# Gathers of a deformable convolution: GpSimd held by PE's turns instead of its own pauses, and fewer signals from VectorE

## The chip, the cores and the metric

One Trainium2 chip; the program runs on one core. The metric is the device time of one execution in microseconds (us). Engines are named as the profile names them: PE (TensorE), DVE (VectorE), ACT (ScalarE), POOL (GpSimd), SP (SyncE).

## What is computed

x has the shape (4, 128, 48, 48), in float32. Two residual layers follow each other, each on the group-normalised input (32 groups):

```python
x = x + _L0_conv_ref(_gn(x), ...)   # deformable 3x3 convolution, batch norm, relu
x = x + _L1_conv_ref(_gn(x), ...)   # plain 3x3 convolution with a bias
```

The first layer sets the time. An ordinary 3x3 convolution gives 27 channels for each pixel: for each of nine taps a shift in y, a shift in x and a mask. Each tap then reads its image at a shifted, fractional place:

```python
y0 = floor(py); x0 = floor(px); ly = py - y0; lx = px - x0
return corner(y0i, x0i, (1 - ly) * (1 - lx)) + corner(y0i, x0i + 1, (1 - ly) * lx) \
     + corner(y0i + 1, x0i, ly * (1 - lx)) + corner(y0i + 1, x0i + 1, ly * lx)
```

The four corners of each place are weighted, summed, multiplied by the mask, and the nine taps are contracted over 128 channels with the weights of the convolution.

## The kernel before, in words

**Units, items, chunks.** The 9216 pixels are cut into 24 chunks of 384 pixels, a chunk into three tiles of 128. A unit is one tap of one tile: 128 pixels, whose four corners (4 x 128 channels each) are fetched by one gather from a table in DRAM into `g`, a pixel to a partition. An item is three units: a tap of all three tiles, nine items to a chunk (in the first and the last chunk an item holds three taps of one tile; the last chunk has ten items). There are 648 units and 217 items. `g` holds one chunk.

**An item's way through the engines**, each of which works its instructions off in the order of the program:

- POOL issues its three gathers (L357). It waits for the chunk's indices (`idx_ready`) and, from the second chunk on, for the additions that last read the same place of `g`.
- ACT scales corner 0 by its weight into the PSUM bank `PA` (`scale_item`, L617), when the gathers have landed and the additions of the item before the last are done.
- DVE adds the other three corners in three rounds (`lerp_item`, L841), two into `PA`, the third into `acc`.
- PE turns the sums from pixels on partitions to channels on partitions (`turn_item`, L463), when the additions are done and ACT has copied the item before the last out of `TP`.
- ACT copies the turned item to `cols` (`copy_cols`, L596). It does so three items late: after scaling item k it copies item k-3 (in the first and the last chunk one item late).
- PE contracts it into `CO` (`conv_item`, L452), two items late (there one).

**Work for the chunks that follow** stands between the items in each engine's program. PE takes the offset convolution of later chunks in pieces (L412), the last tap of chunk c+1 ahead of the turn of item 0 of chunk c. ACT copies that result (`copy_offsets`, L571) after the scaling of item 1; PE turns it (L421); DVE makes indices and weights of chunk c+1 from it (`indices`, L777 to L813) after the additions of item 2; ACT makes the mask (L577). PE turns the sums of validity of chunk c+1 (`turn_v`, L427) after item 6, and ACT copies them (`copy_v`, L588) after scaling item 7.

**Signals.** Engines wait on semaphores that count. Each of DVE's nine additions of an item counts `lerped` up by one, and each addition of the second and third round waits for the addition on the same unit one round before. Each scaling counts `scaled`. Each step of `indices` counts `index_step`, 15 a chunk, and waits for an earlier one. Each gather counts 16 up on the semaphore of its item, but for the pauses: in every third item the second gather counts on `paused`, and POOL waits for it right after it has issued the third:

```python
).then_inc(paused if n == PAUSE_UNIT and pauses_to(c, i) else gathered[i], 16)
if pauses_to(c, i):
    pl.wait_ge(paused, 16 * pauses_to(c, i))
```

After the last chunk come the batch norm, the relu and the second layer, which the change leaves as they are.

Of the kernel before, what the change touches and what calls it, by code (L numbers as in the profile page):

```python
# [6 lines left out]
ALU = mybir.AluOpType  # L7
ACT = mybir.ActivationFunctionType

P = 128  # L10
# [16 lines left out]
RSTEPS = 4 + 2 * NEWTON  # L27
LERPS = 3 * TILES

STEPS = 15  # L30
SHORT_STEPS = 12

BY_TILE = (0, ALL - 1)

# [1 line left out]
LAST_SETS = ((0, 1, 2), (3, 4, 5), (6, 7), (8,))  # L36

TILE_ROWS = 3
LERP = 3

PAUSE_EVERY, PAUSE_UNIT = 3, 1

SUMS, TURNS = 5, 3

# [48 lines left out]
    return sum(len(items(i)) for i in range(c))  # L93


def pauses_to(c, i):

    n = first_item(c) + i + 1
    return n // PAUSE_EVERY if n % PAUSE_EVERY == 0 and n < first_item(ALL) - 1 else 0


def units_before(c, i):

    return c * TAPS * TILES + sum(len(units) for units in items(c)[:i])


def all_items():
    return [(c, i) for c in range(ALL) for i in range(len(items(c)))]

# [10 lines left out]

def pos_step(part):

    return (SHORT_STEPS + (part - 1) * STEPS if part else 0) + 2


def landed(c, i):

    return 16 * sum(len(items(e)[i]) - (1 if pauses_to(e, i) else 0) for e in range(c + 1) if i < len(items(e)))

BANDS = 4  # L130
BR = H // BANDS
# [12 lines left out]
def build(nc, x_d, tab_d, woff_d, wconv_d, w1_d, boff_d, par_d, grid_d, out_d):  # L144

    with ExitStack() as ctx:
# [94 lines left out]
        v_ready = sem("v_ready")  # L241
        v_turned = sem("v_turned")
        v_copied = sem("v_copied")
        paused = sem("paused")
# [80 lines left out]
        def _(pl):  # L325
# [62 lines left out]
        def _(pe):  # L388
# [161 lines left out]
        def _(act):  # L550
# [57 lines left out]
            def scale_item(c, i):  # L608
                s = first_item(c) + i
                act.wait_ge(gathered[i], landed(c, i))  # L610
                if pauses_to(c, i):
                    act.wait_ge(paused, 16 * pauses_to(c, i))
                if s > 1:

                    act.wait_ge(lerped, (units_before(c, i - 1) if i else units_before(c - 1, len(items(c - 1)) - 1)) * LERP)
                for n, (k, t) in enumerate(items(c)[i]):
                    nc.scalar.activation(PA[s % 2][:, n * P:(n + 1) * P], g[:, k, t, 0, :], ACT.Copy,  # L617
                                         scale=wt[:, c % 2, 0, t, k:k + 1]).then_inc(scaled, 1)
# [85 lines left out]
        def _(dve):  # L704
# [53 lines left out]
                stats_done[0] += CHUNKS  # L758
                aggregate(CHUNKS)

            steps = [0]

            def indices(c, part, lo=0, hi=TILES):
                def step(ins):
                    steps[0] += 1
                    ins.then_inc(index_step, 1)
                    dve.wait_ge(index_step, steps[0])

                assert steps[0] + 2 == pos_step(part)
                s = steps[0]  # L770
# [3 lines left out]
                mv_y, mv_x = less_frac[:, n, 0:9], less_frac[:, n, 9:18]  # L774

                dve.wait_ge(om_turned, part + 1)
                nc.vector.scalar_tensor_tensor(low[:, n], ot[:, n, 0:18], -0.5, grid[:, j, n], ALU.add, ALU.add).then_inc(index_step, 1)  # L777
# [4 lines left out]
                nc.vector.tensor_scalar(pos[:, n], pos[:, n], -1.0, float(H), ALU.max, ALU.min).then_inc(index_step, 1)  # L782
                dve.wait_ge(index_step, s + 3)
                nc.vector.tensor_scalar(row[:, n], low[:, n, 0:9], -ROUND, float(SIDE), ALU.add, ALU.mult).then_inc(index_step, 1)
                dve.wait_ge(index_step, s + 5)
                nc.vector.scalar_tensor_tensor(idx[:, c % 2, n], low[:, n, 9:18], float(b * TABLE + SIDE + 1) - ROUND, row[:, n], ALU.add, ALU.add).then_inc(idx_ready, 1)
                nc.vector.scalar_tensor_tensor(less_frac[:, n], low[:, n], -ROUND, pos[:, n], ALU.add, ALU.subtract).then_inc(index_step, 1)
                steps[0] = s + 6
                dve.wait_ge(index_step, s + 6)
                step(nc.vector.tensor_scalar(rest[:, n], less_frac[:, n], 1.0, None, ALU.add))  # L790
                dve.wait_ge(mask_ready, part + 1)
                nc.vector.tensor_tensor(my[:, 0, n], mask[:, n], rest[:, n, 0:9], ALU.mult).then_inc(index_step, 1)
                steps[0] += 1
                step(nc.vector.scalar_tensor_tensor(my[:, 1, n], mask[:, n], -1.0, mv_y, ALU.mult, ALU.mult))
                for q in range(4):
                    if q % 2:
                        last = nc.vector.scalar_tensor_tensor(wt[:, c % 2, q, n], my[:, q // 2, n], -1.0, mv_x, ALU.mult, ALU.mult)
                    else:
                        last = nc.vector.tensor_tensor(wt[:, c % 2, q, n], my[:, q // 2, n], rest[:, n, 9:18], ALU.mult)
                    if q < 3:  # L800
                        last.then_inc(index_step, 1)
                        steps[0] += 1
                last.then_inc(wt_ready, 1)
                if hi < TILES:
                    return


                step(nc.vector.tensor_scalar(edge[:], pos[:], -1.0, float(H), ALU.mult, ALU.add))
                step(nc.vector.scalar_tensor_tensor(inside[:], pos[:], 1.0, edge[:], ALU.add, ALU.min))
                step(nc.vector.scalar_tensor_tensor(vm[:], inside[:, :, 0:9], 1.0, mask[:], ALU.min, ALU.mult))  # L810
                if c:
                    dve.wait_ge(v_turned, c)
                nc.vector.scalar_tensor_tensor(vsum[:], inside[:, :, 9:18], 1.0, vm[:], ALU.min, ALU.mult).then_inc(v_ready, 1)  # L813

            def tile_statistics(t):
                dve.wait_ge(out_copied, ALL + t)
# [8 lines left out]
            def lerp_item(c, i):  # L825
                units = items(c)[i]
                s = first_item(c) + i
                done = units_before(c, i)
                dve.wait_ge(gathered[i], landed(c, i))
                if pauses_to(c, i):  # L830
                    dve.wait_ge(paused, 16 * pauses_to(c, i))

                dve.wait_ge(scaled, done + len(units))
                for q in range(1, 4):
                    for n, (k, t) in enumerate(units):
                        if q > 1:
                            dve.wait_ge(lerped, done * LERP + (q - 2) * len(units) + n + 1)
                        if q == 3 and n == 0 and s >= SUMS:
                            dve.wait_ge(turned, s - SUMS + 1)
                        a = PA[s % 2][:, n * P:(n + 1) * P]  # L840
                        nc.vector.scalar_tensor_tensor(acc[:, s % SUMS, n, :] if q == 3 else a, g[:, k, t, q, :],  # L841
                                                       wt[:, c % 2, q, t, k:k + 1], a, ALU.mult, ALU.add).then_inc(lerped, 1)

            statistics(0)
            deviation(0)
# [151 lines left out]
```

## Time and profile before

| what | value |
|---|---|
| median of 3 runs | 1211.45 us (1196.14 to 1214.2) |
| the profiled execution | 1200.35 us |
| its span, first to last instruction | 1198.6 us |
| busy: PE, DVE, POOL, ACT | 62%, 57%, 56%, 31% of the span |
| granted PE clock, mean share | 0.737 |
| gathers | 648, 169.91 MB of 181.50 MB moved |
| mean DMA rate over the span | 151 GB/s |

The profile shows one execution. A row of the timeline gives the start of an instruction, how long it took, its engine and line, what it writes and reads, and in brackets how long its engine had been idle before it and whose signal ended that. "issue" there means that no signal was found that ended the wait, "remote" that the signal's sender was not found. A matmul's end is modelled, so what follows a PE instruction is read from its start, its time and the start of the one who waited.

### The profile page before, as it was taken

Reading aid. Unit: us, or ns where it says so; the run is one execution under the profiler, and the core shown is the slowest. Engines: PE = TensorE matmul, PEld = TensorE weight load, DVE = VectorE, ACT = ScalarE, POOL = GpSimd, SP = SyncE. Lnnn points to the kernel's source line nnn. Section 1 sums busy time; section 2 is a strip of 40 time slices with the busy share of each in tenths; the row PEclk is TensorE's granted clock in tenths of the full one; section 3 lists DMA queues with packets and bytes.
Section 4 is the critical chain, followed back from the end, with each engine's and each line's share of the span. In section 5 each row is a group of like instructions: output and inputs, shape, how many; then the busy total and the mean of one; then the engine's idle time right before and its main releaser. Section 6 shows DMA issues by size and latency. Waiting matters only on the chain.

```text
span 1198.6 us, 10642 instructions
## 1 busy us (share of the span) xinstructions
PE 741.8 (62%) x2380; PEld 353.6 (29%) x2380; DVE 683.3 (57%) x2662; ACT 372.3 (31%) x1026; POOL 669.1 (56%) x731
## 2 busy tenths in 40 slices
PE   6544566457546646656635646756647656557999
PEld 4321222122212212212212212322212222246776
DVE  3454656438647646647536645646637655765764
ACT  3222223415313322433323323433323323444230
POOL 4566565564665655556556555556555656264552
PEclk9676667678668676686677776686677767667999
DMA  7556464464665565555555555555555656360111
GB/s 286 158 159 191 136 192 140 141 193 121 189 183 149 166 174 158 143 173 158 148 167 159 148 167 159 148 167 161 149 164 159 182 146 190 88 184 6 45 50 60
DMA packets 55971, 181.50 MB, mean 151 GB/s; under 512 B 10980, under 2 KB 11492, under 8 KB 55524
## 3 DMA queue, kind: packets, MB, share of 16 engines
q0 software_dynamic: 51840, 169.91, 49.1%
q1 hardware_dynamic: 3780, 10.32, 2.3%
q10 hardware_dynamic: 288, 0.59, 0.1%
q8 instruction: 20, 0.33, 0.1%
q14 instruction: 43, 0.35, 0.1%
HBM read 176.06 MB, written 4.72 MB: 151 GB/s over the span
## 4 chain that ended last, share of the span: by engine, by line
PE 27%; another core or an unknown queue 26%; DVE 19%; issue 17%; ACT 10%; POOL 1%; DMA 1%; ACTq 0%; DVEq 0%; POOLq 0%
DVE PA L841 11%; ACT PA L617 6%; PE CO L452 6%; PE OMT L412 5%; PE TP L463 5%; DVE acc L841 5%; ACT cols L596 2%; PE TP L535 2%; PE PA L535 2%; PE CO L535 2%; PE OMT L535 1%; PE CO L438 1%; PE VU L535 1%; DMA g<-corner_table,idx 1%
## 5 line engine op out<-in xcount | busy, mean ns | idle before, releaser
L357 POOL DMA_INDIRECT g<-corner_table,idx x648 | 613.2, 946 | 460.2 <-issue 306.7
L841 DVE SCALAR_TENSOR_TENSOR PA<-g,wt,PA 128x128 f32<-128x128 f32 x1296 | 359.3, 349 | 379.4 <-ACT PA L617 220.3
L463 PE MATMUL TP<-ident,acc 128*128 128x128 f32 x648 | 152.6, 358 | 431.0 <-DVE PA L841 216.1
L463 PEld LDWEIGHTS TP<-ident,acc 128*128 128x128 f32 x648 | 87.6, 176 | 585.3 <-DVE PA L841 273.0
L452 PE MATMUL CO<-cols,wcs 128*128 128x384 f32 (+1 forms) x504 | 243.7, 589 | 7.6 <-issue 7.3
L617 ACT ACTIVATE PA<-g,wt 128x128 f32<-128x128 f32 x648 | 203.3, 353 | 144.3 <-DVE acc L841 70.8
L412 PE MATMUL OMT<-xn,woff 128*27 128x384 f32 (+2 forms) x450 | 217.4, 599 | 1.2 <-ACT mask L577 0.7
L841 DVE SCALAR_TENSOR_TENSOR acc<-g,wt,PA 128x128 f32<-128x128 f32 x648 | 188.8, 341 | 23.5 <-DVE acc L841 14.4
L596 ACT ACTIVATE cols<-TP 128x384 f32<-128x384 f32 (+1 forms) x217 | 102.0, 470 | 101.3 <-remote 56.7
L452 PEld LDWEIGHTS CO<-cols,wcs 128*128 128x128 f32 x504 | 101.0, 257 | 33.5 <-issue 31.6
L588 ACT ACTIVATE vt<-VU 9x384 f32<-9x384 f32 x24 | 11.5, 480 | 252.5 <-remote 226.5
L412 PEld LDWEIGHTS OMT<-xn,woff 128*27 128x27 f32 x450 | 40.4, 119 | 138.2 <-issue 134.5
L303 POOL TENSOR_TENSOR g<-xn 128x288 f32<-128x288 f32 (+1 forms) x60 | 42.0, 736 | 34.1 <-ACT xn L692 33.0
L571 ACT ACTIVATE om<-OMT,boff 27x384 f32<-27x384 f32 (+2 forms) x25 | 14.0, 558 | 123.1 <-remote 111.0
L438 PE MATMUL CO<-vt,ut 9*128 9x384 f32 (+1 forms) x56 | 39.2, 798 | 0.0
L577 ACT ACTIVATE mask<-OMT 128x27 f32<-128x27 f32 (+2 forms) x25 | 4.8, 193 | 79.3 <-DVE pos L778 58.9
L777 DVE SCALAR_TENSOR_TENSOR low<-OMT,grid 128x54 f32<-128x54 f32 (+2 forms) x25 | 5.3, 211 | 30.2 <-PE OMT L421 16.7
L295 POOL TENSOR_TENSOR x<-x,o 128x576 f32<-128x576 f32 x8 | 11.5, 1459 | 13.4 <-ACT o L680 13.3
L581 ACT ACTIVATE std<-OMT,eps 128x1 f32<-128x1 f32 x4 | 1.0, 261 | 52.9 <-PE OMT L395 52.9
L427 PE MATMUL VU<-ident,vsum 128*9 128x128 f32 x72 | 14.2, 315 | 4.1 <-issue 4.1
L535 PE MATMUL OMT<-g,w 128*128 128x288 f32 x48 | 14.6, 444 | 2.2 <-DVE g L303 2.2
L438 PEld LDWEIGHTS CO<-vt,ut 9*128 9x128 f32 x56 | 13.1, 289 | 8.6 <-issue 8.6
(125 smaller groups left out, 507.9 us busy)
## 6 DMA issues: line engine op xcount, KB each, us to landing
g<-corner_table,idx POOLq DMA_INDIRECT x648
out_dram<-x SPq DMA_DIRECT2D x16, 288.0 KB, 2.1
x<-x_dram SPq DMA_DIRECT2D x3, 1152.0 KB, 7.4
wconv<-wconv_dram SPq DMA_DIRECT2D x1, 576.0 KB, 5.3
w<-w_dram SPq DMA_DIRECT2D x1, 576.0 KB
x<-x_dram ACTq DMA_DIRECT2D x1, 384.0 KB, 5.1
x<-x_dram SPq DMA_DIRECT2D x1, 384.0 KB, 4.8
x<-x_dram ACTq DMA_DIRECT2D x1, 192.0 KB, 3.6
```

Source lines behind the costliest of these rows:

```text
L303: return eng.tensor_tensor(mixed[:, m, first:first + rows, :], p, q, op)
L357: pl.indirect_dma_start(out=g[:, k, t].rearrange("p q c -> p (q c)"), out_offset=None, in_=tab_d, in_offset=bass.IndirectOffsetOnAxis(ap=i ...
L412: last = nc.tensor.matmul(OM[:, first * W:(first + rows) * W], woff[:, k, :], xn[:, row + k // 3:row + k // 3 + rows, k % 3:k % 3 + W], st ...
L427: last = nc.tensor.transpose(VT[:, t * P:(t + 1) * P], vsum[:, t, :], ident[:])
L438: nc.tensor.matmul(co_bank(c, t)[:, lo:hi], ut[:, c // CHUNKS % 2, :], vt[:, lo:hi], start=True, stop=False)
L452: last = nc.tensor.matmul(co_bank(c, t)[:, t * P:t * P + size], wcs[:, c // CHUNKS % 2, k, :], cols[:, s % TURNS, n * P:n * P + size], sta ...
L463: last = nc.tensor.transpose(TP[s % 2][:, n * P:(n + 1) * P], acc[:, s % SUMS, n, :], ident[:])
L535: last = nc.tensor.matmul(MX[h % 2][m][:, 0:HB], w, mixed[:, m, r:r + BR, :], start=(ky == 0), stop=(ky == 2))
L571: nc.scalar.activation(om[:, lo:hi], OM[:, lo:hi], ACT.Identity, bias=boff[:]).then_inc(om_copied, 1)
L596: nc.scalar.activation(cols[:, s % TURNS, 0:size], TP[s % 2][:, 0:size], ACT.Copy).then_inc(copied, 1)
L617: nc.scalar.activation(PA[s % 2][:, n * P:(n + 1) * P], g[:, k, t, 0, :], ACT.Copy, scale=wt[:, c % 2, 0, t, k:k + 1]).then_inc(scaled, 1)
L841: nc.vector.scalar_tensor_tensor(acc[:, s % SUMS, n, :] if q == 3 else a, g[:, k, t, q, :], wt[:, c % 2, q, t, k:k + 1], a, ALU.mult, ALU. ...
```

## The change

POOL no longer pauses: all three gathers of every item count on the item's own semaphore, and `paused` is gone with the waits for it on POOL, ACT and DVE. In its place POOL waits, ahead of the gathers of each item from the fifth on, until PE has turned the item four before (`LEAD`). DVE counts `lerped` once per round instead of once per addition, so three times an item, and a round waits for the whole round before. ACT counts `scaled` once an item. `indices` has the same 18 instructions in another order with six counted steps.

```diff
-STEPS = 15
-SHORT_STEPS = 12
+STEPS = 6
-PAUSE_EVERY, PAUSE_UNIT = 3, 1
+LEAD = 4
@@ gpsimd, ahead of and after an item's gathers
-                        pl.wait_ge(lerped, units_before(c - 1, used + 1) * LERP)
-                    for n, (k, t) in enumerate(units):
+                        pl.wait_ge(lerped, (first_item(c - 1) + used + 1) * LERP)
+                    if first_item(c) + i >= LEAD:
+                        pl.wait_ge(turned, first_item(c) + i - LEAD + 1)
+                    for k, t in units:
                         pl.indirect_dma_start(
...
-                        ).then_inc(paused if n == PAUSE_UNIT and pauses_to(c, i) else gathered[i], 16)
-                    if pauses_to(c, i):
-                        pl.wait_ge(paused, 16 * pauses_to(c, i))
+                        ).then_inc(gathered[i], 16)
@@ tensor, turn_item
-                pe.wait_ge(lerped, units_before(c, i + 1) * LERP)
+                pe.wait_ge(lerped, (s + 1) * LERP)
@@ scalar, scale_item
-                if pauses_to(c, i):
-                    act.wait_ge(paused, 16 * pauses_to(c, i))
...
-                                         scale=wt[:, c % 2, 0, t, k:k + 1]).then_inc(scaled, 1)
+                    last = nc.scalar.activation(PA[s % 2][:, n * P:(n + 1) * P], g[:, k, t, 0, :], ACT.Copy, scale=wt[:, c % 2, 0, t, k:k + 1])
+                last.then_inc(scaled, 1)
@@ vector, lerp_item
-                if pauses_to(c, i):
-                    dve.wait_ge(paused, 16 * pauses_to(c, i))
-                dve.wait_ge(scaled, done + len(units))
+                dve.wait_ge(scaled, s + 1)
                 for q in range(1, 4):
+                    if q > 1:
+                        dve.wait_ge(lerped, s * LERP + q - 1)
+                    if q == 3 and s >= SUMS:
+                        dve.wait_ge(turned, s - SUMS + 1)
                     for n, (k, t) in enumerate(units):
-                        if q > 1:
-                            dve.wait_ge(lerped, done * LERP + (q - 2) * len(units) + n + 1)
-                        if q == 3 and n == 0 and s >= SUMS:
-                            dve.wait_ge(turned, s - SUMS + 1)
                         a = PA[s % 2][:, n * P:(n + 1) * P]
...
-                                                       wt[:, c % 2, q, t, k:k + 1], a, ALU.mult, ALU.add).then_inc(lerped, 1)
+                                                              wt[:, c % 2, q, t, k:k + 1], a, ALU.mult, ALU.add)
+                    last.then_inc(lerped, 1)
@@ vector, indices (part of it)
                 dve.wait_ge(index_step, s + 1)
-                nc.vector.tensor_scalar(low[:, n], low[:, n], ROUND - 1.0, ROUND + H - 1.0, ALU.max, ALU.min).then_inc(index_step, 1)
-                dve.wait_ge(index_step, s + 2)
+                nc.vector.tensor_scalar(low[:, n], low[:, n], ROUND - 1.0, ROUND + H - 1.0, ALU.max, ALU.min)
                 nc.vector.tensor_scalar(pos[:, n], pos[:, n], -1.0, float(H), ALU.max, ALU.min).then_inc(index_step, 1)
```

POOL's instructions over seven rows early in the program (the second and third chunk), before, with what each waits for; a row with x2 holds the two further gathers of an item:

```order
L357 DMA g<-corner_table,idx 128x512 [waits lerped,paused]
L357 DMA g<-corner_table,idx 128x512 x2
L357 DMA g<-corner_table,idx 128x512 [waits lerped]
L357 DMA g<-corner_table,idx 128x512 x2
L357 DMA g<-corner_table,idx 128x512 [waits lerped]
L357 DMA g<-corner_table,idx 128x512 x2
L357 DMA g<-corner_table,idx 128x512 [waits lerped,paused]
```

The same stretch of the changed kernel:

```order
L348 DMA g<-corner_table,idx 128x512 [waits turned,lerped]
L348 DMA g<-corner_table,idx 128x512 x2
L348 DMA g<-corner_table,idx 128x512 [waits turned,lerped]
L348 DMA g<-corner_table,idx 128x512 x2
L348 DMA g<-corner_table,idx 128x512 [waits turned,lerped,idx_ready]
L348 DMA g<-corner_table,idx 128x512 x2
L348 DMA g<-corner_table,idx 128x512 [waits turned,lerped]
```

The wait for `paused`, which stood ahead of every third item, is gone, and each item's first gather waits for `turned`.

DVE's additions of one item before (the item is one that a pause is in; `scaled` comes from ACT, `turned` from PE):

```order
L841 SCALAR_TENSOR_TENSOR PA<-g,wt,PA 128x128 [waits scaled,paused,gathered8]
L841 SCALAR_TENSOR_TENSOR PA<-g,wt,PA 128x128 x2
L841 SCALAR_TENSOR_TENSOR PA<-g,wt,PA 128x128 [waits lerped] x3
L841 SCALAR_TENSOR_TENSOR acc<-g,wt,PA 128x128 [waits turned,lerped]
L841 SCALAR_TENSOR_TENSOR acc<-g,wt,PA 128x128 [waits lerped] x2
```

and in the changed kernel:

```order
L817 SCALAR_TENSOR_TENSOR PA<-g,wt,PA 128x128 [waits scaled,gathered3]
L817 SCALAR_TENSOR_TENSOR PA<-g,wt,PA 128x128 x2
L817 SCALAR_TENSOR_TENSOR PA<-g,wt,PA 128x128 [waits lerped]
L817 SCALAR_TENSOR_TENSOR PA<-g,wt,PA 128x128 x2
L817 SCALAR_TENSOR_TENSOR acc<-g,wt,PA 128x128 [waits turned,lerped]
L817 SCALAR_TENSOR_TENSOR acc<-g,wt,PA 128x128 x2
```

Each addition of the second and third round waited before; now only the first of a round does, for the last addition of the round before.

## Rows read from the trace of the kernel before

**Rows 1.** The page's head.

```profile
span 1198.6 us, 10642 instructions
```

**Rows 2.** Groups by line: operation, shapes, count | busy us, mean ns | idle before, releasers.

```profile
L357 POOL DMA_INDIRECT g<-corner_table,idx x648 | 613.2, 946 | 460.2 <-issue 306.7 <-DMA g<-corner_table,idx 79.1 <-DVE PA L841 41.8
```

**Rows 3.** Instructions on tile g: ns min/median/max, first and last start us.

```profile
L357 POOL DMA_INDIRECT g<-corner_table,idx x648: 940/947/1099, 16.2 to 1075.8; - x162
```

**Rows 4.** Waits: who waited for whom, us in total, times, longest us.

```profile
POOL g L357 <- issue: 306.7, 535, 8.9
...
ACT vt L588 <- remote: 226.5, 20, 15.9
...
ACT om L571 <- remote: 111.0, 16, 10.9
...
POOL g L357 <- DMA g<-corner_table,idx: 79.1, 46, 3.0
...
DVE PA L841 <- DVE PA L841: 18.3, 32, 1.1
```

**Rows 5.** Timeline, POOL: start us, us taken, operation, [idle before <- releaser].

```profile
597.73 0.95 POOL L357 DMA_INDIRECT g<-corner_table,idx  x1 [0.31 <-issue]
600.46 0.95 POOL L357 DMA_INDIRECT g<-corner_table,idx  x1 [1.79 <-DMA g<-corner_table,idx]
...
623.05 0.95 POOL L357 DMA_INDIRECT g<-corner_table,idx  x1 [0.30 <-issue]
...
632.68 0.95 POOL L357 DMA_INDIRECT g<-corner_table,idx  x1 [8.68 <-issue]
```

**Rows 6.** Timeline, PE and ACT, 601 to 612 us.

```profile
601.62 0.49 PE L427 MATMUL VU<-ident,vsum 128*9 128x128 f32 x3
...
602.04 1.47 PE L412 MATMUL OMT<-xn,woff 128*27 128x384 f32 x4
...
609.94 0.48 ACT L588 ACTIVATE vt<-VU 9x384 f32<-9x384 f32 x1 [11.71 <-remote]
610.33 0.93 ACT L617 ACTIVATE PA<-g,wt 128x128 f32<-128x128 f32 x3
...
611.20 0.46 ACT L596 ACTIVATE cols<-TP 128x384 f32<-128x384 f32 x1
...
611.81 0.88 PE L463 MATMUL TP<-ident,acc 128*128 128x128 f32 x3 [8.29 <-issue]
```

**Rows 7.** Timeline, PE, ACT and DVE, 617 to 632 us.

```profile
617.15 0.83 PE L412 MATMUL OMT<-xn,woff 128*27 128x384 f32 x2
...
626.45 0.57 ACT L571 ACTIVATE om<-OMT,boff 27x384 f32<-27x384 f32 x1 [9.56 <-remote]
...
631.73 0.19 DVE L786 SCALAR_TENSOR_TENSOR idx<-low,row 128x27 int32<-128x27 f32 x1
```

**Rows 8.** Windows: us, PE, PEld, DVE, ACT, POOL busy, PEclk, DMA share, GB/s.

```profile
625.00:627.00 2.00, 0.00 (x0) 0.00 (x0) 0.00 (x0) 0.56 (x2) 0.00 (x0) 0.50 0.38 119
627.00:629.00 2.00, 0.59 (x3) 0.62 (x4) 1.01 (x4) 1.26 (x5) 0.00 (x0) 0.50 0.00 0
```

**Rows 9.** Timeline, ACT, and a window, 296 to 298 us.

```profile
296.87 0.48 ACT L588 ACTIVATE vt<-VU 9x384 f32<-9x384 f32 x1 [4.83 <-PE VU L427]
...
296.00:298.00 2.00, 2.00 (x9) 0.61 (x7) 1.43 (x5) 1.13 (x4) 0.94 (x1) 1.00 0.02 8
```

**Rows 10.** Timeline, DVE: two items from start to start, then steps of the indices.

```profile
613.72 1.64 DVE L841 SCALAR_TENSOR_TENSOR PA<-g,wt,PA 128x128 f32<-128x128 f32 x6
...
616.04 1.64 DVE L841 SCALAR_TENSOR_TENSOR PA<-g,wt,PA 128x128 f32<-128x128 f32 x6
...
632.31 0.18 DVE L792 TENSOR_TENSOR my<-mask,rest 128x27 f32<-128x27 f32 x1
...
632.41 0.18 DVE L794 SCALAR_TENSOR_TENSOR my<-mask,less_frac 128x27 f32<-128x27 f32 x1
...
632.62 0.19 DVE L799 TENSOR_TENSOR wt<-my,rest 128x27 f32<-128x27 f32 x1
```

More of the change, by code:

```diff
@@ L93, in first_item @@
     return sum(len(items(i)) for i in range(c))
[L96 to L104, printed above, removed]
 def all_items():
@@ L121, in pos_step @@
 def pos_step(part):
-    return (SHORT_STEPS + (part - 1) * STEPS if part else 0) + 2
+    return part * STEPS + 1
 def landed(c, i):
-    return 16 * sum(len(items(e)[i]) - (1 if pauses_to(e, i) else 0) for e in range(c + 1) if i < len(items(e)))
+    return 16 * sum(len(items(e)[i]) for e in range(c + 1) if i < len(items(e)))
 BANDS = 4
@@ L610, in scale_item @@
                 act.wait_ge(gathered[i], landed(c, i))
-                if pauses_to(c, i):
-                    act.wait_ge(paused, 16 * pauses_to(c, i))
                 if s > 1:
-                    act.wait_ge(lerped, (units_before(c, i - 1) if i else units_before(c - 1, len(items(c - 1)) - 1)) * LERP)
+                    act.wait_ge(lerped, (s - 1) * LERP)
                 for n, (k, t) in enumerate(items(c)[i]):
-                    nc.scalar.activation(PA[s % 2][:, n * P:(n + 1) * P], g[:, k, t, 0, :], ACT.Copy,
-                                         scale=wt[:, c % 2, 0, t, k:k + 1]).then_inc(scaled, 1)
+                    last = nc.scalar.activation(PA[s % 2][:, n * P:(n + 1) * P], g[:, k, t, 0, :], ACT.Copy, scale=wt[:, c % 2, 0, t, k:k + 1])
+                last.then_inc(scaled, 1)
             for i in (1, 3):
@@ L759, in statistics @@
                 aggregate(CHUNKS)
-            steps = [0]
             def indices(c, part, lo=0, hi=TILES):
[L764 to L770, printed above, removed]
+                s = part * STEPS
                 b, j = divmod(c, CHUNKS)
@@ L773, in indices @@
                 n = slice(lo, hi)
-                mv_y, mv_x = less_frac[:, n, 0:9], less_frac[:, n, 9:18]
+                my_y, my_x = less_frac[:, n, 0:9], less_frac[:, n, 9:18]
+                whole = hi == TILES
                 dve.wait_ge(om_turned, part + 1)
-                nc.vector.scalar_tensor_tensor(low[:, n], ot[:, n, 0:18], -0.5, grid[:, j, n], ALU.add, ALU.add).then_inc(index_step, 1)
+                nc.vector.scalar_tensor_tensor(low[:, n], ot[:, n, 0:18], -0.5, grid[:, j, n], ALU.add, ALU.add)
@@ L781, in indices @@
                 dve.wait_ge(index_step, s + 2)
-                nc.vector.tensor_scalar(pos[:, n], pos[:, n], -1.0, float(H), ALU.max, ALU.min).then_inc(index_step, 1)
+                nc.vector.tensor_scalar(row[:, n], low[:, n, 0:9], -ROUND, float(SIDE), ALU.add, ALU.mult).then_inc(index_step, 1)
+                if whole:
+                    nc.vector.tensor_scalar(edge[:], pos[:], -1.0, float(H), ALU.mult, ALU.add)
                 dve.wait_ge(index_step, s + 3)
-                nc.vector.tensor_scalar(row[:, n], low[:, n, 0:9], -ROUND, float(SIDE), ALU.add, ALU.mult).then_inc(index_step, 1)
@@ L791, in indices @@
[L791 to L794, printed above, removed]
+                dve.wait_ge(index_step, s + 4)
+                last = nc.vector.tensor_scalar(rest[:, n], less_frac[:, n], 1.0, None, ALU.add)
+                if whole:
+                    last = nc.vector.scalar_tensor_tensor(inside[:], pos[:], 1.0, edge[:], ALU.add, ALU.min)
@@ new lines, in indices @@
+                last.then_inc(index_step, 1)
+                dve.wait_ge(mask_ready, part + 1)
+                dve.wait_ge(index_step, s + 5)
+                nc.vector.tensor_tensor(my[:, 0, n], mask[:, n], rest[:, n, 0:9], ALU.mult)
+                last = nc.vector.scalar_tensor_tensor(my[:, 1, n], mask[:, n], -1.0, my_y, ALU.mult, ALU.mult)
+                if whole:
+                    last = nc.vector.scalar_tensor_tensor(vm[:], inside[:, :, 0:9], 1.0, mask[:], ALU.min, ALU.mult)
+                last.then_inc(index_step, 1)
@@ L795, in indices @@
+                dve.wait_ge(index_step, s + 6)
                 for q in range(4):
                     if q % 2:
-                        last = nc.vector.scalar_tensor_tensor(wt[:, c % 2, q, n], my[:, q // 2, n], -1.0, mv_x, ALU.mult, ALU.mult)
+                        last = nc.vector.scalar_tensor_tensor(wt[:, c % 2, q, n], my[:, q // 2, n], -1.0, my_x, ALU.mult, ALU.mult)
                     else:
                         last = nc.vector.tensor_tensor(wt[:, c % 2, q, n], my[:, q // 2, n], rest[:, n, 9:18], ALU.mult)
-                    if q < 3:
-                        last.then_inc(index_step, 1)
-                        steps[0] += 1
@@ L803, in indices @@
                 last.then_inc(wt_ready, 1)
[L804 to L813, printed above, removed]
+                if whole:
+                    if c:
+                        dve.wait_ge(v_turned, c)
+                    nc.vector.scalar_tensor_tensor(vsum[:], inside[:, :, 9:18], 1.0, vm[:], ALU.min, ALU.mult).then_inc(v_ready, 1)
@@ L827, in lerp_item @@
                 s = first_item(c) + i
[L828 removed]
                 dve.wait_ge(gathered[i], landed(c, i))
[L830 to L833 removed]
+                dve.wait_ge(scaled, s + 1)
                 for q in range(1, 4):
+                    if q > 1:
+                        dve.wait_ge(lerped, s * LERP + q - 1)
+                    if q == 3 and s >= SUMS:
+                        dve.wait_ge(turned, s - SUMS + 1)
                     for n, (k, t) in enumerate(units):
[L836 to L839 removed]
                         a = PA[s % 2][:, n * P:(n + 1) * P]
[L841 to L842 removed]
+                        last = nc.vector.scalar_tensor_tensor(acc[:, s % SUMS, n, :] if q == 3 else a, g[:, k, t, q, :],
+                                                              wt[:, c % 2, q, t, k:k + 1], a, ALU.mult, ALU.add)
+                    last.then_inc(lerped, 1)
             statistics(0)
```

5 lines of the change are left out of this document (1 added, 4 removed).

## The prediction

> **What bounds the kernel now.** I read the groups of instructions by line first, to find the engine that paces the gather stage, then the waits, then the timeline of one chunk (600 to 633 us) engine by engine, and the DMA share in short windows. Times are those of the profiled execution.
>
> The stage in which the sums are gathered runs from the first gather at 16.2 us to the last at 1075.8 [rows 3], so 1060.9 us with the last one's own 1.25; the span is 1198.6 [rows 1], which leaves 137.7 us before and after it. POOL issues 648 gathers of 0.946 us [rows 2], and where nothing holds it, 0.30 us lie between two [rows 5]: 1.25 us each, 810 us in all. POOL therefore stands still for 1060.9 - 810 = 250.9 us of the stage, 10.45 us in each of the 24 chunks. DVE is the next engine: an item of nine additions takes 2.33 us from start to start when its data is there [rows 10], against 3.75 us for its three gathers.
>
> Two things stop POOL. One is its own pause after every ninth gather: 1.79 us instead of 0.30 in the pause shown [rows 5]; 46 waits on a landing sum to 79.1 us [rows 4]. The other stands at the chunk's end: POOL has issued all 27 gathers and waits 8.68 us for the next chunk's indices [rows 5]. The "issue" waits of 306.7 us in 535 [rows 4] hold this one: 535 x 0.30 is 160.5, the other 146 are such waits.
>
> Why the indices are late is the core of it. PE's last turn of the sums of validity (L427) is recorded as done at 601.62 + 0.49 = 602.11, and PE goes quiet at 603.5 [rows 6]. ACT needs only PE's signals to copy the result, yet starts at 609.94, 7.8 us later; its wait is put down to "remote" [rows 6]. The offsets go the same way: PE's last tap ends at 617.15 + 0.83 = 617.98, ACT copies at 626.45, 8.5 us later [rows 7]. That is when the last gather lands: it was issued until 624.0 [rows 5], and the DMA share falls from 0.38 to 0 around 626.5 [rows 8], 2.4 us after the issue's end. Where few gathers run, the signal is prompt: at 296.87 ACT's copy follows PE's turn directly, with a DMA share of 0.02 around it [rows 9]. So this trace shows PE's signals held back while gathers run, and let go when the DMA goes quiet. These two waits of ACT cost it 226.5 and 111.0 us [rows 4]; DVE, PE and in the end POOL (through idx) stand behind them. It is a convoy: ACT's copy at 626.45 stands ahead of the scaling of item 2, so items 2 to 8 of the chunk, seven, lie gathered by then; POOL runs far ahead, which keeps PE's signals held, which makes the next indices late.
>
> **The change part by part.** *Pauses removed:* 46 waits of 79.1 us in place of 46 x 0.30 give POOL 65 us [rows 4]; what is late next is the limit below.
>
> *Limit of four items:* POOL may issue item s only when PE has turned s-4. In the code a turn of s waits for the copy of s-2, which ACT makes after scaling s+1, so POOL's limit in effect hangs on the landing of an item three behind. Without held signals that loop is: three gathers, 3 x 1.25 - 0.30 = 3.45; landing 2.4; scaling 0.93 and copy 0.46; turn 0.88 [rows 6]; some 0.2 of hand-overs: 8.3 us. The three items that POOL issues in that time take 3 x 3.75 = 11.25. The wait is therefore hidden as long as PE's signal is less than 2.9 us late, and both lateness rows above are far beyond this. Behind the waiting instruction on POOL stand only further gathers; who waits for them are ACT and DVE. But a POOL that stands still lets the DMA run dry after 2.4 us, and then the signals come (at 626.45 above). So a stall has a natural length: 2.4 for the landing and 0.75 for the restart (idx is written at 631.73 + 0.19 = 631.92, POOL starts at 632.68 [rows 5, 7]), 3.15 instead of 0.30: 2.85 us lost.
>
> How many stalls a chunk has no row shows. Bounds: none, if the signals are never over 2.9 us late; one per item, nine, if each drain frees one item only. I take one in four items, 2.25 a chunk: at a stall the items landed are mostly scaled, added and turned, so a drain frees nearly the whole lead at once, four items or 15 us of gathers, and the two places where the trace shows the hold in a chunk are also two. 2.25 x 2.85 = 6.4 us a chunk, 154 us over 24.
>
> *The wait for indices goes:* gathers of item (c+1, 0) now wait for the turn of (c, 5), and indices for c+1 are computed after (c, 2), three items before. The 146 us leave; the price is in the stalls above.
>
> *Three signals for an item's sums:* nine signals of DVE become three, but a round of three additions now waits for the end of the whole round before. Additions start 2.33 / 9 = 0.26 us apart and one lasts 0.34 (six take 1.64 [rows 10]); a waiting round then lasts 2 x 0.26 + 0.34 and some 0.04, 0.90 in place of 0.78: an item goes from 2.33 to 2.57 us, 2 x 0.12 more, 52 us of DVE time over 217 items. The nearest rows for such a wait agree: 0.21 us from start to start with one, 0.10 without [rows 10]. It lies beside POOL's 3.75 us per item, which covers it; without that cover, where DVE catches up after a stall, it is at most the 52 us, and the gain is at most the 18.3 us that these additions wait for each other today [rows 4]. I take 0. ACT's one signal for three scalings changes nothing that DVE waits for: it waited for all three already.
>
> *Six counted steps of indices:* fewer dependent starts, about five a chunk at 0.11, 0.6 us of DVE. The instructions up to idx stay six, so the index comes no sooner. I take 0.
>
> The sum: 137.7 + 810 + 154 = 1101.7, with the 1.75 us by which the profiled time (1200.35) exceeds its span 1103.5. The median of the runs, 1211.45, is 0.9% above that execution, so I give 1114 us.
>
> **The rivals.** All are priced by stalls a chunk, 2.85 us each; the break-even lies at 10.45 / 2.85 = 3.7.
>
> *POOL runs free.* Signals are in time because DVE sends a third of them. For it: with DMA quiet they are prompt [rows 9], and pacing by turns keeps PE's signals spread. Against: from 625 us to the arrival at 626.4 DVE is at rest [rows 8] and sends nothing, and PE's signal of 617.98 is held all the same [rows 7], so DVE's number is not the whole cause. Time: 137.7 + 810 + about 6 + 1.75 = 955, on the median's scale 965 us. The Trainium skill, SBUF — State Buffer, "Who interferes with whom", says that DMA never contends with a compute engine and that PE waits on nobody. [...]
>
> *The stall moves, nothing is won.* ACT is blocked by a held signal at two places a chunk, and after the drain only the items up to that place are free. Then those two cost a second stall each: about 3.7 stalls, the same 10.4 us as now, 1205 to 1215 us. For it: ACT's order is unchanged, both copies still stand ahead of the next scaling. Against: POOL no longer reaches nine items ahead, so PE's signals meet shorter bursts.
>
> *Slower: POOL chained to PE's held signal.* Before, a held signal stopped ACT while POOL went on; now it stops gathers too. If a drain frees two items instead of four, POOL stands still 4.5 times a chunk: 12.8 us, 137.7 + 810 + 308 + 1.75 = 1257, 1268 us on the median's scale. For it: the lateness of 7.8 and 8.5 us is three times the slack. Against: the drain itself ends the hold. It decides from 3.7 stalls on.
>
> **How the numbers follow.** Forecast (1.5 to 3 stalls a chunk, 1060 to 1165 us): 0.50. Free: 0.14. Even: 0.19. Slower: 0.17. A measurement of this kernel tells about 2% from no change, 24 us here. Free and forecast lie below 1187, with a little of the even case: faster 0.65. The even case, less that and with the mildest slow ones: same 0.19. The rest is slower: 0.16. The range reaches from the free case, 970, to 1245, which is four stalls and a little more; the forecast alone has 1060 to 1165. One stall per item, 137.7 + 810 + 9 x 24 x 2.85 + 1.75 = 1565, is the far bound; I leave it out, since the drain frees more than one item unless everything else stands still.
>
> **What would show it.** In the profile after: no gap of POOL that ends on a landing, none of 8 us that ends on idx; instead gaps of about 3 us that end on PE's turn, two or three a chunk, each at the end of 11 to 15 us of unbroken gathers. DVE items 2.57 us apart when fed. ACT's remote waits at vt and om down to well under half of 337 us in sum. Wrong would be: more than 3.7 gaps a chunk, gaps clearly longer than 3.2 us (then the drain does not let signals go), or additions that wait on their own engine for more than 0.1 us a round.

## The result, and the profile after

The kernel after takes 1126.72 us (median of 10 runs, 1112.21 to 1138.08) beside 1211.22 for the kernel before on the same chip: a ratio of 0.9274, with a 95% interval of 0.9221 to 0.9327, so faster by 7.3%. The ratio and its interval go by the runs in the faster of the chip's two states alone, so it is not quite the quotient of the two medians (0.9302). The forecast was 1114 us. The profiled execution of after took 1123.99 us; all rows of after are from it.

The page's head, the group of the gathers, and the gathers' own line (ns min/median/max, first and last start), which answer to [rows 1 to 3]:

```profile
span 1122.1 us, 10757 instructions
```

```profile
L348 POOL DMA_INDIRECT g<-corner_table,idx x648 | 612.9, 946 | 384.6 <-issue 174.0 <-DVE PA L817 107.5 <-DVE acc L817 33.6
```

```profile
L348 POOL DMA_INDIRECT g<-corner_table,idx x648: 940/946/1101, 16.3 to 999.8; - x162
```

A gather costs POOL what it cost before. The stage is 999.8 - 16.3 + 1.25 = 984.7 us long, 76 us shorter; 1122.1 - 984.7 = 137.4 us lie outside it, as before. So the whole gain is time in which POOL no longer stands still: 984.7 - 810 = 174.7 us of standing in place of 250.9.

The waits of after (us in total, times, longest), beside [rows 4]:

```profile
POOL g L348 <- issue: 174.0, 556, 1.7
...
POOL g L348 <- DVE PA L817: 107.5, 29, 6.3
DVE PA L817 <- issue: 99.3, 54, 6.8
...
DVE PA L817 <- remote: 83.1, 16, 7.4
...
POOL g L348 <- PE TP L452: 32.2, 29, 3.9
...
ACT vt L577 <- remote: 29.9, 5, 8.2
ACT om L560 <- remote: 26.7, 8, 6.4
...
POOL g L348 <- DVE idx L767: 13.0, 1, 13.0
```

The waits on a landing are gone, and of the waits for indices the first chunk's alone is left (13.0). No "issue" wait is over 1.7 us, where one of before was 8.68 [rows 5]. ACT's remote waits at vt and om fell from 337.5 us to 56.6. Part of these waits is put down to other releasers in after; all of ACT's idle time ahead of the two copies fell from 375.6 us to 143.7. The two groups of before, then of after:

```profile
L588 ACT ACTIVATE vt<-VU 9x384 f32<-9x384 f32 x24 | 11.5, 480 | 252.5 <-remote 226.5
...
L571 ACT ACTIVATE om<-OMT,boff 27x384 f32<-27x384 f32 (+2 forms) x25 | 14.0, 558 | 123.1 <-remote 111.0
```

```profile
L577 ACT ACTIVATE vt<-VU 9x384 f32<-9x384 f32 x24 | 11.5, 479 | 99.0 <-issue 43.6
...
L560 ACT ACTIVATE om<-OMT,boff 27x384 f32<-27x384 f32 (+2 forms) x25 | 13.8, 554 | 44.7 <-remote 26.7
```

New is a wait of DVE in front of its own additions: 83.1 us "remote" (9.7 before) and a part of the 99.3, of which one case follows. Counted over the 648 POOL rows, 51 gaps are over 1 us longer than the usual 0.30, 2.1 a chunk, and they exceed it by 3.32 us on average (median 2.88); before there were 75, the pauses among them.

The gaps stand at two fixed places. Of the 47 in the 22 middle chunks, 23 lie ahead of the gathers of items 2 to 4, and 22 ahead of items 7 and 8. This is one of each, in one chunk: POOL, then PE's turn on which the first gap hangs (timeline: start, us taken, [idle before <- releaser]).

```profile
227.53 0.95 POOL L348 DMA_INDIRECT g<-corner_table,idx  x1 [0.30 <-issue]
231.64 0.94 POOL L348 DMA_INDIRECT g<-corner_table,idx  x1 [3.17 <-DVE PA L817]
...
249.14 0.94 POOL L348 DMA_INDIRECT g<-corner_table,idx  x1 [0.30 <-issue]
255.72 0.94 POOL L348 DMA_INDIRECT g<-corner_table,idx  x1 [5.63 <-DVE PA L817]
```

```profile
226.19 0.52 PE L452 MATMUL TP<-ident,acc 128*128 128x128 f32 x3 [0.15 <-issue]
```

The gather at 231.64 had to wait for the turn of the item four before it, which is the turn shown here. PE was done with it at 226.71, before POOL even stopped at 228.48, and POOL started again 4.9 us after PE's end. The trace also keeps, for a part of the signals, the time at which a semaphore was counted up (the views do not print it): this one was counted at 230.88, 4.2 us after PE's end and 2.4 us after POOL's last issue, and POOL took another 0.76 us to start. That is the stall that the prediction described, 2.4 and 0.75. (The releaser "DVE PA" in POOL's rows is the nearest event, not the cause; that item's sums were done at 223.74.) The second gap begins with another engine. DVE, PE and windows (us, then PE, PEld, DVE, ACT, POOL busy, PEclk, DMA share, GB/s) ahead of it:

```profile
244.67 0.86 DVE L817 SCALAR_TENSOR_TENSOR PA<-g,wt,PA 128x128 f32<-128x128 f32 x3
252.21 0.87 DVE L817 SCALAR_TENSOR_TENSOR PA<-g,wt,PA 128x128 f32<-128x128 f32 x3 [6.68 <-issue]
253.12 0.86 DVE L817 SCALAR_TENSOR_TENSOR acc<-g,wt,PA 128x128 f32<-128x128 f32 x3
```

```profile
254.04 0.90 PE L452 MATMUL TP<-ident,acc 128*128 128x128 f32 x3 [4.62 <-DVE acc L817]
```

```profile
251.00:252.50 1.50, 0.00 (x0) 0.00 (x0) 0.29 (x2) 0.00 (x0) 0.00 (x0) 0.50 0.51 156
252.50:254.00 1.50, 0.00 (x0) 0.00 (x0) 1.46 (x7) 0.00 (x0) 0.00 (x0) 0.50 0.00 0
```

DVE ends three additions at 245.53; the next three wait for nothing but the signal of those, and start 6.68 us later, 2.1 us after POOL's last issue has ended (250.08). The sums are late, PE turns them at once, and POOL, whose limit this item is, stands for 5.63 us. Of the 22 middle chunks 16 have a gap right at item 7; in these the additions of the item it hangs on, item 3, the first after the index steps, take 9.20 us (median) in place of 2.68, and the gap is 5.23 beyond the usual 0.30. Elsewhere DVE's items start 2.59 us apart where data waits for it (rows of DVE, as [rows 10]):

```profile
605.67 1.77 DVE L817 SCALAR_TENSOR_TENSOR PA<-g,wt,PA 128x128 f32<-128x128 f32 x6
...
608.26 1.77 DVE L817 SCALAR_TENSOR_TENSOR PA<-g,wt,PA 128x128 f32<-128x128 f32 x6
```

### The profile page after: what moved, and what is told of

The parts are those of the page before. It is cut to its first block, busy times and chain, and to the rows that moved or that the text cites. A ratio compares the mean times of both kernels' runs of the same rounds, so it can differ in the third digit from the quotient of the medians.

```text
span 1122.1 us, 10757 instructions
## 1 busy us (share of the span) xinstructions
PE 735.5 (66%) x2380; PEld 352.7 (31%) x2380; DVE 717.8 (64%) x2662; ACT 375.4 (33%) x1026; POOL 668.8 (60%) x731
## 3 DMA queue, kind: packets, MB, share of 16 engines
q0 software_dynamic: 51840, 169.91, 52.3%
## 4 chain that ended last, share of the span: by engine, by line
DVE 28%; PE 20%; issue 19%; another core or an unknown queue 11%; POOL 9%; DMA 8%; ACT 3%; DVEq 0%; ACTq 0%; SPq 0%; POOLq 0%
DVE PA L817 15%; POOL g L348 9%; DMA g<-corner_table,idx 8%; DVE acc L817 6%; PE CO L441 4%; PE TP L452 3%; PE OMT L401 3%; ACT PA L604 2%; PE TP L524 2%; PE PA L524 2%; PE CO L524 2%; PE OMT L524 1%; PE VU L524 1%; ACT cols L585 1%
## 5 line engine op out<-in xcount | busy, mean ns | idle before, releaser
L817 DVE SCALAR_TENSOR_TENSOR PA<-g,wt,PA 128x128 f32<-128x128 f32 x1296 | 376.1, 351 | 280.5 <-issue 99.3
L441 PE MATMUL CO<-cols,wcs 128*128 128x384 f32 (+1 forms) x504 | 246.2, 595 | 2.8 <-ACT cols L585 1.9
L401 PE MATMUL OMT<-xn,woff 128*27 128x384 f32 (+2 forms) x450 | 204.6, 567 | 10.4 <-DVE wt L785 6.7
L283 POOL TENSOR_TENSOR x<-x,o 128x576 f32<-128x576 f32 x8 | 11.5, 1458 | 12.7 <-ACT o L667 12.6
L410 PEld LDWEIGHTS OMT<-ident,om 27*128 27x128 f32 x72 | 9.0, 194 | 23.0 <-issue 22.0
```

What stands on the lines that cost most here:

```text
L401: last = nc.tensor.matmul(OM[:, first * W:(first + rows) * W], woff[:, k, :], xn[:, row + k // 3:row + k // 3 + rows, k % 3:k % 3 + W], st ...
L441: last = nc.tensor.matmul(co_bank(c, t)[:, t * P:t * P + size], wcs[:, c // CHUNKS % 2, k, :], cols[:, s % TURNS, n * P:n * P + size], sta ...
L817: last = nc.vector.scalar_tensor_tensor(acc[:, s % SUMS, n, :] if q == 3 else a, g[:, k, t, q, :], wt[:, c % 2, q, t, k:k + 1], a, ALU.mul ...
```

## The experiments

The ratio is always to the kernel before, run beside it on the same chip. Across the chips used, that kernel's median went from 1166 to 1216 us, and a kernel run twice had ratios up to 1.6% apart (0.9274 and 0.9424 for after), so only ratios of one group of runs are set side by side closely.

**Limit and signals apart.** Four kernels on one chip: the limit with all signals of before (many_lead), the pauses with the fewer signals (few_pauses), and neither limit nor pauses, with the fewer (few_free) and with all signals (many_free).

```diff
 many_lead (kernel before, with)
-    return n // PAUSE_EVERY if n % PAUSE_EVERY == 0 and n < first_item(ALL) - 1 else 0
+    return 0
+                    if first_item(c) + i >= LEAD:
+                        pl.wait_ge(turned, first_item(c) + i - LEAD + 1)
 few_free (kernel after, with)
-                    if first_item(c) + i >= LEAD:
-                        pl.wait_ge(turned, first_item(c) + i - LEAD + 1)
```

many_lead: 

> The kernel before with GpSimd's pauses taken out and the limit of four items on PE's turns put in; nine signals for an item's additions, three for its scalings and 15 index steps stay as before. Theory L (the limit alone ends the long stalls; the signals of VectorE and ScalarE were never what was late): 1105 to 1150 us, within 2% of the kernel after, GpSimd's 8 us gaps for the indices gone. Rival S (fewer signals bring the gain): at least 1180 us. If the counted indices are worth something by themselves, it lies 10 to 25 us above the kernel after.

few_pauses: 

> The kernel after with the limit taken out and the 46 pauses put back; three signals for an item's additions, one for its scalings and six index steps stay. Theory L: 1180 to 1225 us, within 2.5% of the kernel before, with the gaps for the indices still there (they end on PE's late transposes, which these signals do not touch). Rival S: 1105 to 1150 us.

few_free: 

> The kernel after with the limit taken out and no pauses. Theory L: nothing stops GpSimd until it stands at a column buffer nine items on or at the indices, so PE's signals are held longer and the stalls are few and long: 1160 to 1290 us. Rival P (the pauses were only a cost of 79 us of waits, and the limit adds nothing): 1100 to 1150 us, the same as the kernel after. Rival F (free run, transfers hide everything): below 1050 us.

many_free: 

> The kernel before with the pauses taken out and nothing in their place. Theory L: 1180 to 1310 us, not clearly faster than the kernel before, gaps for the indices of 8 us or longer. Rival P: about 1211 - 65 = 1146 us. Rival S sets it beside the kernel before and few_free well below it.

Measured: many_lead 1105.16 us, ratio 0.9497 (0.9445 to 0.9548). few_pauses 1167.53, 0.9989 (0.9936 to 1.0042). few_free 1283.65, 1.1027 (1.0978 to 1.1076). many_free 1264.76, 1.0858 (1.0805 to 1.0910). The limit alone brings the gain, and the fewer signals alone bring nothing. The pauses were no mere cost: without them and without the limit the kernel is 8.6% slower, though 79.1 us of waits [rows 4] are gone. Rivals S, P and F of the expectations are out. Waits of few_free, then of few_pauses:

```profile
ACT vt L574 <- remote: 401.2, 19, 23.3
...
POOL g L345 <- DVE idx L764: 148.8, 23, 13.5
```

```profile
POOL g L352 <- issue: 284.3, 564, 9.2
...
ACT vt L583 <- remote: 174.7, 19, 20.0
...
ACT om L566 <- remote: 130.9, 19, 10.2
```

In few_free ACT stands 401 us for the turned sums of validity, up to 23.3 at a time, and POOL waits for indices in nearly every chunk: the convoy, with nothing to break it. few_pauses looks like the kernel before.

**What the signals cost under the limit, and a longer limit.** On one chip: after once more, after with a signal behind each addition (adds_many), many_lead again, and adds_many with the limit at five items.

```diff
 adds_many (kernel after, with)
-                    if q > 1:
-                        dve.wait_ge(lerped, s * LERP + q - 1)
                     for n, (k, t) in enumerate(units):
+                        if q > 1:
+                            dve.wait_ge(lerped, done * LERP + (q - 2) * len(units) + n + 1)
...
-                    last.then_inc(lerped, 1)
+                                                       wt[:, c % 2, q, t, k:k + 1], a, ALU.mult, ALU.add).then_inc(lerped, 1)
 adds_lead5: the same, and
-LEAD = 4
+LEAD = 5
```

after_again: 

> The kernel after, unchanged, on the chip that also runs the next three. Theory G (one signal for three additions makes VectorE wait at the start of the next round for a signal that has just been sent, and for that signal's delay too; nine signals, each waited for two additions later, cover it): the kernel after is slower than the next two by 10 to 25 us. Theory N (the count of the signals makes no difference): all three within 6 us.

adds_many: 

> The kernel after with a signal behind each of an item's nine additions, each waited for by the addition three further on, as before; one signal for the scalings and six index steps stay. Theory G: 10 to 25 us below the kernel after, VectorE's own waits inside an item (remote 83 us, own engine 10 us) down to about a third. Theory N: within 6 us of the kernel after.

many_lead_again: 

> The kernel with the limit and all signals as before (nine for the additions, three for the scalings, 15 index steps). Against the run before this one it prices the scalings' and the indices' signals alone. Theory L holds them at nothing: within 6 us of it. If the shorter index chain or the two fewer signals of ScalarE help: 6 to 20 us above it.

adds_lead5: 

> As adds_many, with the limit at five items. The loop has 3.75 us more slack before GpSimd stands, but PE's signals then gather behind more transfers and each stall is longer. Theory L (the limit's size trades many short stalls for fewer long ones): within 3% of the limit at four, either way, with fewer gaps over 2 us and a longer mean. If slack alone decides: 20 to 60 us faster. If the length of the hold decides: 20 us or more slower.

Measured: after 1110.51 us, 0.9424 (0.9365 to 0.9483); adds_many 1104.02, 0.9423 (0.9370 to 0.9476); many_lead 1102.76, 0.9399 (0.9343 to 0.9455); the limit at five 1107.56, 0.9466 (0.9410 to 0.9521). None can be told from after. Theory G's 10 to 25 us did not show; if anything is there, it is under 1%. None of these versions can be called better than after. The limit at five has 50 gaps over 1 us where the limit at four has 51 or 52, of much the same length (mean 2.93 us against 2.73 in adds_many, from which it differs by the limit alone, and 3.02 in after), and they lie an item or two later in the chunk. More slack removes no stall.

**Data or issue, the limit's size, the limit's signal.** On one chip, without after; its two ratios above, 0.9274 and 0.9424, stand in for it.

```diff
 small_free (kernel many_free, with)
-out=g[:, k, t].rearrange("p q c -> p (q c)"), out_offset=None, in_=tab_d,
+out=g[:, k, t, 0, :], out_offset=None, in_=tab_d.rearrange("n (q c) -> (n q) c", c=P),
 and every g[:, k, t, q, :] read as g[:, k, t, 0, :]
 lead3 (kernel after, with)
-LEAD = 4
+LEAD = 3
 sums_lead4 (kernel after, with)
-                        pl.wait_ge(turned, first_item(c) + i - LEAD + 1)
+                        pl.wait_ge(lerped, (first_item(c) + i - LEAD + 1) * LERP)
```

small_free: 

> The kernel many_free (no pauses, no limit) with gathers of 512 bytes a row in place of 2048: all four corners are read as the first one, so the output is not the reference's; the rows lie 512 bytes apart in the table; the gathers' count, GpSimd's issue and every signal stay. Theory D (PE's signals are held by the gathers' data on the DMA side): ScalarE's remote waits for the shift and the offsets fall from 407 us to under 100, the gaps for the indices go, and the time falls by over 200 us towards 810 us of issue plus 138 outside, 950 to 1040 us. Rival Q (they are held by GpSimd's issuing of gathers, whatever they move): at least 1150 us, the remote waits over 300 us.

lead3: 

> The kernel after with the limit at three items. The loop of 8.3 us then stands against two items of issue, 7.5 us, so by the prediction's loop GpSimd loses 0.8 us for every two items even where all signals are prompt, 86 us in all, and stalls for held signals are fewer. Theory L with that loop: 1130 to 1200 us, over 100 short gaps. If stalls come only from held signals (rival H): 1090 to 1130 us.

sums_lead4: 

> The kernel after with GpSimd's limit of four items on VectorE's sums in place of PE's turns, so GpSimd no longer stands for PE's signals themselves; VectorE still does, for a buffer of sums five items back. Theory L as the prediction told it (GpSimd must stand for PE's own signals, since its standing lets them through): much of the gain is lost, 1150 to 1250 us, and gaps for the indices come back. Rival A (any limit near four items serves, since every chain leads back to PE's signals within five): within 2% of the kernel after.

Measured: small_free 1266.75 us, 1.0757 (1.0669 to 1.0845), against 1.0858 (1.0805 to 1.0910) for many_free. The DMA queue of the gathers (packets, MB, share of 16 engines) in many_free and in small_free:

```profile
q0 software_dynamic: 51840, 169.91, 46.3%
```

```profile
q0 software_dynamic: 20736, 42.51, 10.9%
```

ACT's wait for the turned sums of validity in many_free, then in small_free:

```profile
ACT vt L588 <- remote: 397.4, 18, 23.8
```

```profile
ACT vt L588 <- remote: 401.1, 18, 23.7
```

A quarter of the bytes, two fifths of the packets, and no less holding: rival Q has it, theory D is out. One chunk of small_free shows it plainly. PE and ACT, POOL's last gather before its gap and the first after, and windows:

```profile
591.37 0.49 PE L427 MATMUL VU<-ident,vsum 128*9 128x128 f32 x3
```

```profile
611.42 0.48 ACT L588 ACTIVATE vt<-VU 9x384 f32<-9x384 f32 x1 [23.69 <-remote]
```

```profile
606.32 0.94 POOL L357 DMA_INDIRECT g<-corner_table,idx  x1 [0.30 <-issue]
615.52 0.94 POOL L357 DMA_INDIRECT g<-corner_table,idx  x1 [8.25 <-DVE PA L841]
```

```profile
600.00:606.00 6.00, 0.00 (x0) 0.00 (x0) 0.00 (x0) 0.00 (x0) 4.70 (x5) 0.50 0.18 55
608.30:611.30 3.00, 0.00 (x0) 0.00 (x0) 0.00 (x0) 0.00 (x0) 0.00 (x0) 0.50 0.00 0
```

PE's turn is done at 591.86. From 600 to 606 no engine but POOL does anything, the DMA engines are busy to 0.18, and the signal is still not through. POOL's last issue ends at 607.26; the DMA engines are empty from 608.3; ACT starts at 611.42, 19.6 us after PE, 4.2 after POOL's issue and 3 after the DMA has gone quiet. The transfers do not hold the signal. POOL's issuing of gathers is what is left, or something that comes with each gather whatever its size, as its 16 counts on the item's semaphore do; no run parts these two.

The Trainium skill, SBUF — State Buffer, "Who interferes with whom", holds that DMA never contends with a compute engine. As far as data goes this run agrees (1.0757 against 1.0858 with a quarter of it); PE had ended its turn at 591.86, and only its signal came late. The Trainium skill, Perfetto Trace Analysis, "DMA Instruction — SWDGE (GPSIMD)", says that the recorded end of such a gather is the end of making its descriptors and not of moving the data; the windows of after agree, with a DMA share of 0.51 between 251.0 and 252.5, behind the last issue's end at 250.08.

lead3 took 1160.32 us, 0.9873 (0.9789 to 0.9958), with 107 gaps over 1 us, 1.70 on average and none of 5 or more; its waits:

```profile
POOL g L348 <- DVE PA L817: 130.7, 109, 3.3
...
POOL g L348 <- PE TP L452: 65.9, 37, 5.2
```

That is theory L with the loop of 8.3 us; rival H is out. Holds have nearly vanished, as POOL stands so often: of the counts that the trace keeps in the gather stage, 6 of PE's 390 come over 1 us after the instruction's end and none of DVE's 700, against 90 of 341 and 51 of 525 in after (243 of 428 and 66 of 1471 before). But the loop itself now costs more than the holds did.

sums_lead4 took 1168.64 us, 0.9937 (0.9896 to 0.9979): nearly the whole gain is lost, as theory L says, and rival A is out. The gaps for the indices that it also expected did not come back (one wait, the first chunk's). ACT's waits did, and PE's counts come late again, 131 of 384 by over 1 us:

```profile
ACT vt L577 <- remote: 158.8, 18, 13.7
ACT om L560 <- remote: 71.8, 9, 14.8
```

**Fewer of PE's signals.** PE's signal for a finished convolution is sent at every third item of the middle chunks, with six buffers of columns; the waits for it are changed to match.

```diff
-SUMS, TURNS = 5, 3
+SUMS, TURNS = 5, 6
+def conv_signals():
+    return [s for s, (c, i) in enumerate(all_items()) if c in BY_TILE or s % 3 == 2]
...
-                last.then_inc(conved, 1)
+                if s in conv_signals():
+                    last.then_inc(conved, 1)
```

convs_third: 

> The kernel after with PE's signal for a finished convolution only at every third item of the 22 middle chunks (six buffers of columns in place of three), so PE sends 15 signals in a chunk in place of 21; the limit and all else stay. Theory B (while gathers are issued PE's signals get through one at a time, some 2.4 us apart where several stand in line, 14 in the 33.8 us that 27 gathers take; 21 sent leave a line that GpSimd's standing must clear, twice in a chunk): gaps over 1 us fall from 51 to under 20, the time by 60 to 130 us against the kernel after, a ratio to the kernel before of 0.82 to 0.89. Rival H (each signal is late by itself, however many are sent; only the turns' lateness stops GpSimd): 45 to 55 gaps, ratio 0.92 to 0.95. If the later copies of columns hurt: above 0.95.

Measured: 1130.32 us, 0.9325 (0.9271 to 0.9380), with 53 gaps over 1 us, 3.32 on average. Theory B is out: with 15 signals a chunk POOL stands as often and as long as with 21. One thing of it is seen all the same: a signal can pass in the middle of the gathers, late. In small_free PE's last convolution before the gap ended at 591.53; that semaphore was counted up at 602.18, and again at 611.34, together with the counts for a turn (611.30) and for the turned sums of validity (611.39).

## Why the prediction came near, and where it missed

*POOL paces the stage; 648 x 1.25 us and 137.7 outside.* Held: 946 ns a gather as before, 137.4 outside.

*PE's signals are held while POOL gathers; the convoy follows from it; the limit breaks it.* Held, and shown by taking parts away: no break at all 1.0858 and 1.1027, a limit that does not stand for PE's own signals 0.9937, the limit on PE's turns 0.9497 with all signals. ACT's remote waits fell from 337.5 us to 56.6, and all its idle time there from 375.6 to 143.7.

*"Let go when the DMA goes quiet."* Wrong as to the cause. With a quarter of the data the hold is as long, and in small_free the signal came 3 us after the DMA was empty. What holds them goes with POOL's issuing of gathers, not with their bytes. The forecast did not suffer, since POOL's standing still ends both.

*A stall costs 2.85 us.* The first gap of a chunk does (2.86 us is the median of the 15 that stand at item 2). Over all 51 it is 3.32: the second gap, at item 7, is mostly longer, and goes beyond the 3.2 us that the prediction had named as a mark of an error.

*2.25 stalls a chunk, since a drain frees the whole lead.* The number was near (2.1), the reason was wrong: the limit at five leaves 50 of them. They stand at two places fixed in the chunk. The prediction named two such places as its second reason, PE's turns at vt and om; but the first gap shown hangs on PE's turn of an item, and the second begins with DVE. That the number came out near is luck.

*The sum of the stalls: 154 us.* 174.7 measured; it is this term that was too small, by 20.7. With the other terms as forecast, 1103.5 + 20.7 is within a microsecond of the 1123.99 measured. The step from there to the median was too large the other way (10.5 us added, 2.7 measured), which is why 1114 missed 1126.72 by only 12.7.

*Three signals for an item's sums: 0.* The first part came as worked out: 2.57 us were forecast from item to item, 2.59 came. The step that failed is that POOL's 3.75 us per item cover it: it priced the wait for a round's signal at its prompt length only, and DVE's signals are held too. One wait of 6.68 us is shown above, and the prediction's own mark of an error (additions that wait for their own engine) is what the trace shows. By the runs this costs little in the end: with no limit and no pauses the fewer signals are 1.6% slower (1.1027 against 1.0858), under the limit adds_many and after are equal (0.9423 and 0.9424). Why the limit makes it free was not shown; a stall that ends sooner at one place may only be met at the next.

*Pauses 65 us, indices 0.* The pauses' waits went, but with nothing in their place the time rose by 8.6%: the pauses had let signals through in the kernel before. The indices' fewer steps show nothing (adds_many 0.9423, many_lead with 15 steps 0.9399).

*The rivals.* Free run: no, 51 gaps are left. Even: no, it needed 3.7 stalls a chunk. Slower: POOL did come to hang on PE's held signal, but at 2.1 places a chunk and not 4.5. The limit at three, which had not been weighed, is nearest to it: 0.9873.

Open stays what in POOL's issuing of a gather holds the other engines' signals, and why some pass at once and others wait for 20 us. The release came 2.1 us after the last issue in one case shown and 4.2 in another. This goes with the kernel: of PE's signals that are counted over 1 us late and in a gap of POOL, the median comes 2.3 us after the last issue in before and in after, and 3.7 to 4.1 in the three kernels without limit or pauses. Why was not shown.

## What to carry to other kernels

Where one engine issues gathers without a break and another waits "remote" for a signal whose instruction has long ended, compare that end, the waiter's start and the end of the last issue: if the start follows the issue's end, the signal may have been held by the issuing, as here, and it is worth trying to make the issuing engine stand for that very signal, within a lead whose loop still fits (four items here, with a gain of 6 to 7%; at three items 1.3% was gained, and with a limit on another engine's signal 0.6%). A pause that looks like waste can be what lets the others go on: run the kernel without it before counting its waits as gain. And a signal that an engine sends to itself is not free either: price it once prompt and once held.

## What the runs showed of the hardware

Signals of PE and of DVE, DVE's to itself among them, arrive late while POOL issues gathers: 4.2 us (PE) and 6.68 us (DVE) in after, 19.6 us (PE) in small_free, where from 600 us on every other engine was idle. Signals of ACT do not: none of the counts kept of them in the gather stage, 495 in before, 281 in after and 690 in small_free, comes over 0.1 us after the instruction's end. In these runs it does not hang on the bytes (169.91 or 42.51 MB, 1.0858 or 1.0757) nor on how many signals PE sends (21 or 15 a chunk, 51 or 53 gaps). A gather of 128 rows costs POOL the same with 2048 bytes a row and with 512: 946 and 944 ns.
